# A new order of the instructions of each engine inside the pipelined body of six transformer layers

## The diff under test

No arithmetic is changed. The functions of a body take the item as an argument, and bodies run from -1, so that a body may also begin the next item (`x_ahead`). All lists are laid out anew: the first of the four attention steps of an item is issued at the end of the body that makes its scores and the other three between the projections of the next; all 16 matmuls of the combination lie in one body; `sums_by_token`, the variance and the norms move to the end of a body; the three Gelu gates stand before the first exponential on ScalarE; scaling the scores and their maxima are split. The lists that are taken away are those in the kernel above.

```diff
+LATE = 3
...
         def bodies(body):
-            for n in range(ITEMS + 4):
-                body(n, known(n), known(n - 1), known(n - 2), known(n - 3), known(n - 4))
+            for i in range(-1, ITEMS + 4):
+                body(i, known(i + 1), *(known(i - k) for k in range(5)))
...
+            def body(i, x_ahead, x_0, x_1, x_2, x_3, x_4):
+                if x_1 is not None: next_wqk(x_1, 2); keys(x_1, 0)
+                if x_0 is not None: queries(x_0, 0)
+                if x_1 is not None: keys(x_1, 1); keys(x_1, 2)
+                if x_4 is not None: next_up(x_4)
+                if x_1 is not None: next_wqk(x_1, 3)
+                if x_0 is not None: queries(x_0, 1)
+                if x_1 is not None: keys(x_1, 3)
+                if x_0 is not None: next_wqk(x_0, 0); queries(x_0, 2); queries(x_0, 3)
+                if x_2 is not None: next_mvo(x_2)
+                if x_0 is not None: next_wqk(x_0, 1)
...
+            def take_to(freed_by, value):
+
+                if ring["to"] is not None:
+                    last, count = ring["to"]
+                    pe.wait_ge(last.sem, count)
+                ring["to"] = (freed_by, value)
...
+            def body(i, x_ahead, x_0, x_1, x_2, x_3, x_4):
+                if x_0 is not None: project(x_0, 0, 1)
+                if x_2 is not None: attend(x_2, 1)
+                if x_0 is not None: project(x_0, 2)
+                if x_4 is not None: spread_rstd(x_4)
+                if x_1 is not None: spread_norms(x_1, 0)
+                if x_4 is not None: up(x_4, 0)
+                if x_0 is not None: project(x_0, 3, 4)
+                if x_2 is not None: attend(x_2, 2)
+                if x_0 is not None: square_sums(x_0, 0)
+                if x_4 is not None: up(x_4, 1)
+                if x_1 is not None: scores(x_1, 0)
+                if x_3 is not None: centred(x_3)
+                if x_0 is not None: project(x_0, 5)
+                if x_2 is not None: attend(x_2, 3)
+                if x_0 is not None: project(x_0, 6, 7)
+                if x_1 is not None: spread_norms(x_1, 1)
+                if x_4 is not None: up(x_4, 2)
+                if x_1 is not None: spread_norms(x_1, 2)
+                if x_0 is not None: square_sums(x_0, 1); project(x_0, 8, 9)
+                if x_4 is not None: down(x_4)
+                if x_1 is not None: scores(x_1, 1)
+                if x_2 is not None: combine(x_2, 0)
+                if x_1 is not None: token_transposes(x_1)
+                if x_2 is not None: combine(x_2, 1)
+                if x_1 is not None: spread_norms(x_1, 3)
+                if x_2 is not None: combine(x_2, 2, 3, 4, 5)
+                if x_1 is not None: scores(x_1, 2)
+                if x_0 is not None: project(x_0, 10)
+                if x_2 is not None: combine(x_2, 6)
+                if x_0 is not None: project(x_0, 11)
+                if x_2 is not None: combine(x_2, 7, 8, 9)
+                if x_0 is not None: project(x_0, 12)
+                if x_1 is not None: scores(x_1, 3)
+                if x_2 is not None: combine(x_2, 10)
+                if x_0 is not None: square_sums(x_0, 2); project(x_0, 13)
+                if x_2 is not None: combine(x_2, 11, 12)
+                if x_0 is not None: project(x_0, 14, 15)
+                if x_2 is not None: combine(x_2, 13, 14)
+                if x_0 is not None: square_sums(x_0, 3)
+                if x_2 is not None: combine(x_2, 15)
+                if x_0 is not None: sums_by_token(x_0)
+                if x_3 is not None: variance(x_3)
+                if x_1 is not None: attend(x_1, 0)
...
+            def body(i, x_ahead, x_0, x_1, x_2, x_3, x_4):
+                if x_0 is not None: products(x_0, 1)
+                if x_4 is not None: normalise(x_4)
+                if x_1 is not None: scale_keys(x_1, 0)
+                if x_0 is not None: products(x_0, 2)
+                if x_4 is not None: gated(x_4, 0)
+                if x_0 is not None: products(x_0, 3, 4)
+                if x_4 is not None: gated(x_4, 1)
+                if x_1 is not None: scale_scores(x_1, 0)
+                if x_0 is not None: products(x_0, 5)
+                if x_1 is not None: scale_keys(x_1, 1)
+                if x_0 is not None: products(x_0, 6, 7)
+                if x_4 is not None: gated(x_4, 2)
+                if x_1 is not None: score_maxima(x_1, 0); scale_keys(x_1, 2)
+                if x_4 is not None: ffn_sum(x_4)
+                if x_1 is not None: prob_sums(x_1, 0); scale_scores(x_1, 1); score_maxima(x_1, 1)
+                if x_0 is not None: products(x_0, 8)
+                if x_1 is not None: scale_keys(x_1, 3)
+                if x_0 is not None: products(x_0, 9)
+                if x_1 is not None: prob_blocks(x_1, 0); prob_sums(x_1, 1); scale_scores(x_1, 2); score_maxima(x_1, 2)
+                if x_0 is not None: products(x_0, 10, 11)
+                if x_1 is not None: prob_blocks(x_1, 1); prob_sums(x_1, 2); scale_scores(x_1, 3); score_maxima(x_1, 3)
+                if x_0 is not None: products(x_0, 12, 13)
+                if x_1 is not None: prob_sums(x_1, 3)
+                if x_0 is not None: products(x_0, 14)
+                if x_1 is not None: prob_blocks(x_1, 2); prob_blocks(x_1, 3)
+                if x_0 is not None: products(x_0, 15)
+                norms(i - 0)
+                if x_ahead is not None: products(x_ahead, 0)
+                if x_2 is not None: attention_sum(x_2)
...
+            def body(i, x_ahead, x_0, x_1, x_2, x_3, x_4):
+                if x_0 is not None: squares(x_0, 2)
+                if x_3 is not None: ffn_tokens(x_3)
+                if x_4 is not None: gates(x_4, 0)
+                if x_0 is not None: squares(x_0, 3)
+                if x_1 is not None: widen_norms(x_1, 1)
+                if x_2 is not None: take_u(x_2, 4)
+                if x_0 is not None: squares(x_0, 4)
+                if x_2 is not None: take_u(x_2, 5)
+                if x_4 is not None: gates(x_4, 1)
+                if x_3 is not None: centred_squares(x_3)
+                if x_1 is not None: widen_norms(x_1, 2)
+                if x_0 is not None: squares(x_0, 5)
+                if x_2 is not None: take_u(x_2, 6, 7)
+                if x_0 is not None: squares(x_0, 6, 7)
+                if x_4 is not None: gates(x_4, 2)
+                if x_0 is not None: squares(x_0, 8)
+                if x_1 is not None: widen_norms(x_1, 3); exponentials(x_1, 0); copy_tokens(x_1)
+                if x_0 is not None: squares(x_0, 9)
+                if x_1 is not None: exponentials(x_1, 1)
+                if x_0 is not None: squares(x_0, 10, 11)
+                if x_ahead is not None: tokens(x_ahead)
+                if x_1 is not None: exponentials(x_1, 2)
+                if x_0 is not None: squares(x_0, 12, 13)
+                if x_1 is not None: exponentials(x_1, 3)
+                if x_0 is not None: squares(x_0, 14, 15); copy_sums(x_0)
+                if x_1 is not None: take_u(x_1, 0, 1)
+                if x_ahead is not None: squares(x_ahead, 0, 1)
+                if x_0 is not None: widen_norms(x_0, 0)
+                if x_1 is not None: take_u(x_1, 2, 3)
...
+            def body(i, x_ahead, x_0, x_1, x_2, x_3, x_4):
+                if x_0 is not None: rotate(x_0, 1, 1)
+                if x_1 is not None: less_max(x_1, 1); normal_probs(x_1, 0); normal_probs(x_1, 1); less_max(x_1, 2)
+                if x_0 is not None: rotate(x_0, 2, 0); rotate(x_0, 2, 1)
+                if x_1 is not None: normal_probs(x_1, 2); less_max(x_1, 3); normal_probs(x_1, 3)
+                if x_0 is not None: rotate(x_0, 3, 0); rotate(x_0, 3, 1)
+                if x_ahead is not None: rotate(x_ahead, 0, 0); rotate(x_ahead, 0, 1)
+                if x_0 is not None: less_max(x_0, 0)
+                if x_ahead is not None: rotate(x_ahead, 1, 0)
```

More of the change, by code:

```diff
@@ L806, in _ @@
             sp.wait_ge(init, 2)
[L808 to L813, removed]
-                        for half in range(2):
[L815 to L845, removed]
@@ new lines, in queries, with keys @@
+            def queries(n, g):
+                sp.wait_ge(rot_done.sem, rot_done.at(n, 2 * g + 1))
+                if n:
+                    sp.wait_ge(s_ready.sem, s_ready.at(n - 1, g + 1))
+                for p in range(2):
+                    for half in range(2):
+                        sp.dma_start(qp[64 * half:64 * half + 64, g, p], qr[64 * p:64 * p + 64, half]).then_inc(qp_loaded.sem, 16)
+            def keys(n, g):
+                sp.wait_ge(keys_done.sem, keys_done.at(n, g + 1))
+                if UNITS * n + g:
+                    sp.wait_ge(s_ready.sem, UNITS * n + g)
+                for p in range(2):
+                    for z in range(2):
+                        for half in range(2):
+                            src, dst = 64 * p + 32 * z, 64 * half + 32 * z
```

(170 more changed lines are left out.)

465 lines of the change are left out of this document (92 added, 373 removed).

## The computation

```python
def attn_layer(x, Wqkv, qs, ksc, Wo):          # 16 heads of 64, windows of 32 tokens
    q, k, v = jnp.split(x @ Wqkv, 3, -1)        # per head below
    q = l2norm(q) * qs
    k = l2norm(k) * ksc
    q = q * cos * scale + rotate_half(q) * sin * scale
    k = k * cos * inv + rotate_half(k) * sin * inv
    out = local_attention(q, k, v)              # own window and the one before, softmax
    return out.transpose(0, 2, 1, 3).reshape(b, n, INNER) @ Wo
...
def ffn_layer(x, g, bln, W1, b1, W2, b2):
    xn = (x - mu) / jnp.sqrt(var + 1e-05) * g + bln
    a, gate = jnp.split(xn @ W1 + b1, 2, -1)
    return a * jax.nn.gelu(gate, approximate=False) @ W2 + b2
...
for i in range(6):
    x = attn_layer(shift_tokens(x), ...) + x
    x = ffn_layer(shift_tokens(x), ...) + x
```

## The kernel as it stood

| what | value |
|---|---|
| time of the kernel before | 4776.33 us |
| profiled execution: time, span | 4774.15 us, 4772.1 us |
| mean granted TensorE clock | 0.907 |
| PE busy | 3856.9 us (81%) |
| DVE busy | 2901.5 us (61%) |
| ACT busy | 1967.4 us (41%) |
| POOL busy | 1755.6 us (37%) |
| one step of the softmax of four heads: less the maximum (POOL), exponential (ACT), sum (DVE), normalise (POOL), transposition (DVE) | 1903, 1057, 1217, 1903, 1240 ns |

### One profiled run, no edit

How to read it: one execution, slowest core, us unless ns; L and a number is a source line. 1 busy time by engine, 2 the same in 40 slices (tenths; PEclk the granted TensorE clock), 3 DMA queues, 4 the chain that set the end, 5 groups by cost and what they waited for, 6 DMA issues and landing times. The chain is left out here.

```text
span 4772.1 us, 75469 instructions
## 1 busy us (share of the span) xinstructions
PE 3856.9 (81%) x30396; PEld 1880.8 (39%) x30396; DVE 2901.5 (61%) x3256; ACT 1967.4 (41%) x2808; POOL 1755.6 (37%) x958
## 2 busy tenths in 40 slices
PE   5788668888888888888888888888888888888876
PEld 3222134444443444434444344444444444444443
DVE  3788467566665665656656666566665666656552
ACT  2477633434434334343343443434434344343432
POOL 2222144343443433434334343343433434334330
PEclk7899989998988989898899998998989999899888
DMA  5322122222222222222222222222222222222121
GB/s 171 79 64 51 57 62 58 49 57 51 54 58 53 55 45 60 52 57 57 48 51 61 54 60 48 48 64 45 64 53 46 58 54 54 58 50 58 41 45 41
DMA packets 181480, 273.27 MB, mean 57 GB/s; under 512 B 43024, under 2 KB 69776, under 8 KB 179472
## 3 DMA queue, kind: packets, MB, share of 16 engines
q1 hardware_dynamic: 176816, 251.13, 23.1%
q10 hardware_dynamic: 4320, 17.32, 1.0%
HBM read 47.41 MB, written 19.55 MB: 14 GB/s over the span
## 5 line engine op out<-in xcount | busy, mean ns | idle before, releaser
L1053 DVE SCALAR_TENSOR_TENSOR ly_prod<-ly_pj_ps,ly_gains,ly_tables 128x1024 f32<-128x1024 f32 x768 | 967.4, 1263 | 375.0 <-ACT ly_sq L1185 371.5
L1185 ACT ACTIVATE ly_sq<-ly_pj_ps 128x512 f32<-128x512 f32 x768 | 458.4, 597 | 1587.5 <-PE ly_pj_ps L877 1584.8
L877 PE MATMUL ly_pj_ps<-ly_xs,ly_wqk 128*128 128x512 f32 x1536 | 914.4, 681 | 25.2 <-DMA ly_b<-in_b 17.8
L1288 POOL TENSOR_TENSOR ly_sx<-ly_sx,ly_smax 128x1024 f32<-128x1024 f32 x192 | 365.3, 1903 | 1160.3 <-DVE ly_smax L1087 1160.3
L960 PE MATMUL ly_to_ps<-ly_u,ly_mvo 128*128 128x512 f32 x1536 | 785.5, 627 | 0.9 <-DVE x_all L1120 0.9
L947 PE MATMUL ly_pair_ps<-ly_pt,ly_xt 32*128 32x512 f32 x3072 | 486.9, 757 | 243.5 <-DVE ly_hid L1113 116.1
L1284 POOL TENSOR_TENSOR ly_qr<-ly_prod 128x1024 f32<-128x1024 f32 x192 | 453.0, 2359 | 504.3 <-DVE ly_prod L1053 492.3
L1284 POOL TENSOR_TENSOR ly_kr<-ly_prod 128x1024 f32<-128x1024 f32 x192 | 452.6, 2357 | 499.2 <-DVE ly_prod L1053 483.3
L927 PE MATMUL ly_pair_ps<-ly_kbd,ly_qp 128*32 128x128 f32 x12288 | 427.1, 298 | 213.0 <-DMA ly_kbd<-ly_kr 212.8
L1215 ACT COPY ly_u<-ly_pair_ps 128x1024 f32<-128x1024 f32 x384 | 370.0, 1015 | 497.8 <-PE ly_pair_ps L947 497.8
L927 PEld LDWEIGHTS ly_pair_ps<-ly_kbd,ly_qp 128*32 128x32 f32 x12288 | 375.6, 120 | 298.4 <-issue 298.4
(11 more groups left out here) (105 smaller groups left out, 4044.9 us busy)
## 6 DMA issues: line engine op xcount, KB each, us to landing
ly_qp<-ly_qr SPq DMA_DIRECT2D x768, 128.0 KB, 2.4
ly_kbd<-ly_kr SPq DMA_DIRECT2D x1536, 64.0 KB, 2.0
ga_parts_dram<-ga_parts SPq DMA_DIRECT2D x16, 384.0 KB, 2.4
mvo_dram<-ga_folded_vo ACTq DMA_DIRECT2D x6, 1024.0 KB, 5.0
ga_qs<-ga_parts_dram SPq DMA_DIRECT2D x96, 64.0 KB
ga_ks<-ga_parts_dram SPq DMA_DIRECT2D x96, 64.0 KB
ly_wqk<-in_wqk SPq DMA_DIRECT2D x24, 256.0 KB, 3.4
ly_mvo<-mvo_dram SPq DMA_DIRECT2D x6, 1024.0 KB, 5.1
```

Source lines behind the costliest of these rows:

```text
L877: pe.matmul(pj_ps[:, j % 2, :], wqk[:, g, j % TILES, :], xs[:, n % 2, WIN:], start=True, stop=True).then_inc(proj_ready.sem, 1)
L1053: dve.scalar_tensor_tensor(prod[:, k], pj_ps[:, j % 2, :].unsqueeze(1).to_broadcast([P, 2, N]), gains[:, n // B, k:k + 1], tables[:, table ...
L1185: act.activation(sq[:, k, :], pj_ps[:, j % 2, :], ACT.Square).then_inc(sq_done.sem, 1)
L1288: pool.tensor_tensor(sx[:, g % 2], sx[:, g % 2], smax[:, g % 2].unsqueeze(3).to_broadcast([P, T, 4, SPAN]), ALU.subtract).then_inc(s_less. ...
```

## Forecast, written ahead of the run

The prediction took TensorE to bound the layers, with a floor of about 71.3 us a body. Removing 14.4 - 4.5 = 9.9 us of waits in each of 48 bodies saves 475 us, giving 4300 us, range 4120 to 4600.

## Timing with the edit

The kernel now needs 18.0% less time.

The kernel with the new order takes 3913.67 us at the median (3910.94 to 3918.2) against 4776.23 us: 0.820 of the time before, 95% interval 0.818 to 0.822. That is 862.6 us less, and under the low end of the forecast range.

A forecast was written before the change was run, and what follows sets the result against it.

The forecast's parts named there:

- 14.4 us of waits: TensorE's waits in front of five lines of the kernel before, 504.6 us in total, as a share of each 85.7 us body.
- 4.5 us of waits: Waits in a body that handovers not counted should leave under the new order, out of 14.4 us.
- about 71.3 us is the floor by its busy time: TensorE's unchanged work in a body of 85.7 us; VectorE's busy time was put at 53 us.
- 96.2 us of waiting: TensorE's wait for the copy of the sums, which in the new order no longer queues behind an exponential.
- The feared way to a slower time: End-of-body attention step waits for the last softmax; 2.5 us a body beyond waits removed gives 4896 us; slower by over 0.5%: 0.09.
- Spreading the attention steps: Attention steps set apart give the copies out of the ring (45.3 + 41.3 us of waits) projections to hide behind.
- The gates side by side: Three gates together, so that table loads of 1.28 us no longer stand between exponentials and gates.
- 475 us: Total saving forecast: 14.4 - 4.5 = 9.9 us in each of 48 bodies.

## Looking back

### Why the prediction was wrong

The main cause of the outcome: the new order takes 11.4 of TensorE's 14.4 us of waits out of each of 48 bodies, and because no long wait is left, the granted clock of the layers goes from 0.915 to 1.00, worth another 7.3 us. Together they are 18.7 of the measured 18.9 us a body, 85.7 to 66.8.

- Right: which engine bounds the layers (TensorE), and that the new lists cover nearly all of its waits. The forecast left 4.5 us of waits, 3.0 were measured; that term was 1.5 us a body off, 72 us in 48 bodies. It had been set without a sum behind it, so that it came this near is partly luck.
- The step that failed: "its work is not changed, so about 71.3 us is the floor by its busy time". The matmuls are the same, but their busy time had been taken at a granted clock of 0.915 (the forecast itself quoted 0.91 to 0.92), and was held fixed. It measured 63.9 us. This term is 7.4 us a body, about 355 us, and by itself brings the forecast of 4300 us to about 3945 us.
- That the clock is a cost of its own was tested on both kernels. In the kernel before, useless matmuls in front of two of its longer waits, with their causes left as they were, raised the clock to 0.975 and cut the time by 134.6 us to 4638 us. In the new kernel, one idle piece of 3.9 us put into each body made the body 5.9 us longer at a clock of 0.97, two pieces of 2.0 us 5.4 us.
- Where the kernel before lost its clock: 109 of 259 us of full clock lost, from 1500 to 4500 us, stand behind the wait for the copy of the sums, 63 behind that for the probabilities, 44 behind the gates, 43 behind the key DMAs. The forecast had the first as 96.2 us of waiting and no more; in the new kernel that wait is gone. This share goes by the last wait of over 0.5 us ahead of each stretch of low clock, and only the waits for probabilities and key DMAs were tested, by the filling.
- The feared way to a slower time, the last softmax chain ahead of the attention step at the end of the body, did not come about: TensorE waits only 0.2 us a body at an attention step for ScalarE's copies and 0.5 us for a gate, and none for the probabilities.
- On the parts, the forecast was half right. Spreading the attention steps and using the combination as filler both carry the gain: with the four attention steps of an item put back in a row the new kernel took 4420 us, with the 16 matmuls of the combination in a row 4432 us. The gates side by side hardly do: with the two saved table loads put back alone the new kernel took 3923 us. And the parts are not a sum: in the kernel before, moving the first attention step alone to a later place gave 4761 us, since other waits took the place of its own.
- 48 bodies of 18.9 us would be 907 us, and 862.6 were measured. From the first to the last rotary product on VectorE, before (582.6 to 4584.3 us) and after (583.4 to 3744.8 us), the gain is 840 us; the filling and emptying bodies, with fewer items in flight, would gain less. They were not measured one by one. The forecast multiplied by 48 as well; with the same share off, its 475 us would be some 23 us too many (an estimate from these times).

### What to carry to other kernels

A busy time read at a granted clock under 1.00 is no floor: price removed waits as the waits plus (1 - granted clock) of the stretch, if the waits that go are those behind which the clock falls. Which those are is read over many bodies: in the one body looked at first here, the wait that cost the most clock over all bodies was one of the shorter ones (1.9 us, against 2.8 at the median). In a pipelined body in which each engine keeps its own order, count on moving the lists together (one step moved alone gave 17 us of 863), and cut a large piece of the bounding engine's work that can lie anywhere in the body (here the 16 matmuls of the combination, 15.5 us a body) into filler for the stretches in which the other engines have most to do.

### What the runs showed of the hardware that was not expected

- A VectorE step of 0.2 to 0.3 us on SBUF operands alone was held for nearly the whole of GpSimd's addition beside it: 2.28 us at the median in the new kernel, integer or float, ending when the addition ended. VectorE's products, which read PSUM and a table in SBUF, are not held: 140 of them that overlap such an addition for most of their time took 1.28 us at the median, as did the others. The Trainium skill (SBUF — State Buffer, Who interferes with whom) describes a pair of ports that GpSimd and VectorE share, and that the one that issues first holds for its whole instruction; the rows agree: the addition began at 2009.99 us, the step at 2010.15, and with the addition made to wait for that step, a step that began 0.04 us ahead of the addition kept its 0.30 us while the next one was held for 2.33. Letting GpSimd wait for the norms, in a place where it was idle for 6 us a little later, took 53 us off (3914 to 3861 us).
- Filling a wait with matmuls that nobody reads made a kernel 2.8% faster.
- Idle pieces of 2.0 us already lowered the mean clock of the layers, to 0.99 with one a body and 0.98 to 0.99 with two; the clock fell behind 9 of 28 of the single pieces, and behind all 28 pieces of 3.9 us.
